# A two-image convolution and attention network on one core: one maximum moved from slot 6 to slot 9, and layer 1's weights, table and diagonals made during layer 0's last projection

## The chip, the core and the metric

The program runs on one core of a Trainium2 chip. The core has a matrix engine (PE, with its weight load PEld), a vector engine (DVE), an activation engine (ACT), a general engine (POOL) and a sync engine (SP) that here only issues DMAs. They run side by side and wait for each other through semaphores. All of them work out of one on-chip memory (SBUF); PE writes its results into eight banks of PSUM. The metric is the device time of one execution in microseconds (us), lower is better.

## The reference, cut to what matters

```python
# x: (2, 256, 64, 64) f32; layer 0 is attention over 4096 tokens, 4 heads of 64 channels
def _L0_conv_ref(x, gn_scale, gn_bias, w_qkv, b_qkv, w_proj, b_proj):
    ...
    qkv = jnp.einsum('oc,bct->bot', w_qkv, xn) + b_qkv[None, :, None]
    q, k, v = jnp.split(qkv_h, 3, axis=1)
    w = jnp.einsum('bct,bcs->bts', q * scale, k * scale)
    w = jax.nn.softmax(w.astype(jnp.float32), axis=-1).astype(qkv.dtype)
    a = jnp.einsum('bts,bcs->bct', w, v).reshape(b, c, t)
    h = jnp.einsum('oc,bct->bot', w_proj, a) + b_proj[None, :, None]
    return (xf + h).reshape(b, c, *spatial)

def _L1_conv_ref(x, ...):
    h = _batchnorm(x, bn1_g, bn1_b)
    qkv = _dw_sep_conv(h, qkv_dw, qkv_pw)      # 3x3 per channel, then 1x1
    ...
    attn = (attn + _rel_pos_bias(rel_table)) * SCALE
    ...
    o = _dw_sep_conv(o, out_dw, out_pw)
```

Layers 2 and 3 (a gate over all tokens, a normalisation by chosen groups of channels) follow and are not touched.

## The kernel before

**Layer 0.** There are 8 pairs of image and head (`HEADS`, `hh`), and for each 8 blocks of 512 queries (`tb`): 64 steps, numbered `g`. A step goes over the 4096 keys in 16 slots `j` of 256 keys. In a slot PE makes the scores (`scores`, L1541, eight instructions into `st`), ACT takes their exponential (L664) into one of four buffers `prob`, and PE weights the values with the exponential of the slot before (`weighted_values`, L1552, into `pvo`). POOL adds the exponentials of slots 0 to 11 (L581, L585), DVE the rest (L934, L938).

The exponential needs the maximum of each row of scores first, so every step also makes, for the step after it, 32 units of coarse scores: a unit is two PE instructions (`unit`, L1522) into one of two PSUM banks `mx`, and a maximum by DVE over that bank (`unit_max`, L914). A unit may start on PE once DVE has taken the unit before the last (`mx_free`). How many units stand in which slot is a table written by hand, `UNITS_IN_SLOT`: its first row serves the 8 steps of the last head, its second the 56 steps in which the next head's queries and keys are made as well. PE puts the first unit of a slot ahead of its scores, the second behind them, and the rest behind the weighted values. In slot 6 (`PROJ_SLOT`) it also makes 512 columns of the next head's queries and keys (`next_parts`, L1512, two pieces of four instructions, with one unit between them, the remaining ones behind). ACT takes their high parts in slot 7 (L612); DVE takes their low parts (`low_parts`, L898, two instructions) in slot 8, behind that slot's maxima and ahead of those of slot 9.

**From layer 0 to layer 1.** After the last step of an image, PE multiplies by `w_proj` in 32 pieces (`project`, L1570) and DVE adds each to the image `X` (`add_out`, L971) and takes its statistics. `layer0_done` is raised after the last of these. SP waits for it and then issues the loads of layer 1: 15 DMAs of weights (`load_weights`) and 8 of the table of relative positions (`load_table`). POOL waits for it too; it then clears the borders of the padded image `H` (L596, L597), makes the 36 diagonal matrices of the depthwise convolutions (L544 to L553, in `later_constants`) and some small constants (L557 to L569). Meanwhile DVE and ACT turn the statistics into a scale and a shift and fill `H` with the normalised image (ACT L703, DVE L1087). PE's first convolution (`convolve`, L1654) waits for the borders, for the 36 diagonals and for five of the eight blocks of `H`; it runs in four chunks of 36 taps and row groups, and when a chunk ends ACT (L713) and DVE copy it out.

The weights, the table and the diagonals lie in the same part of SBUF (`arena`) that layer 0 uses: the weights of layer 1 over keys, table and diagonals over the values and the four buffers `prob`.

## Time and profile before

| | |
|---|---|
| time, median of 3 runs | 3232.75 us (3230.24 to 3233.01) |
| the profiled execution | 3235.02 us, of which 3233.3 us from the first to the last instruction (its span) |
| PE busy | 3041.9 us (94%) |
| DVE busy | 2304.6 us (71%) |
| POOL busy | 1764.1 us (55%) |
| ACT busy | 1447.6 us (45%) |
| layer 0 | up to 2632 us of the span |
| DMA | 24.00 MB of data, and 3.59 MB in a queue that holds instructions |

All rows that follow are of this one execution, in microseconds from its first instruction. A row of the timeline gives a start, a duration, an engine and an operation; several operations in a row on one engine are merged into one row with their count. The bracket behind it is idle time of the engine just before it, and who ended it. The ends of PE's rows are modelled, so two PE rows are best compared by their starts. "issue" means that an engine waited for nothing that the profile can name.

### The profile page before, as it was taken

The page shows a single profiled execution, that of the slowest core. Times are in us where ns is not written, and L with a number is a line of the kernel's source. Part 1 is how long each engine was busy: PE and PEld are TensorE (multiplying, and loading weights), DVE is VectorE, ACT ScalarE, POOL GpSimd, SP SyncE. Part 2 cuts the span into 40 slices and gives each one's busy share as a digit, 9 for nine tenths or more (in the row PEclk, how much of TensorE's full clock was granted, in tenths as well). Part 3 has the DMA queues.
Part 4 walks back from the last instruction along what each step waited for, and adds up shares of the span by engine and source line. Part 5 has one row for each costly group of instructions (what it writes and reads, how often), then busy time and mean ns, then how long its engine had stood idle before and what let it go on. Part 6 is the DMA issues. An engine that isn't in the chain of part 4 may idle for free.

```text
span 3233.3 us, 65845 instructions
## 1 busy us (share of the span) xinstructions
PE 3041.9 (94%) x27966; PEld 2120.1 (66%) x27966; DVE 2304.6 (71%) x3720; ACT 1447.6 (45%) x1719; POOL 1764.1 (55%) x838
## 2 busy tenths in 40 slices
PE   5999999999999999999999999999999969999994
PEld 3566777776777777576777777677788835555454
DVE  6788888877778878768788886788888752434454
ACT  2455555545555555345555554555545512222241
POOL 0577666766667777457766775677777840000000
PEclk9999999999999999999999999999999989999997
DMA  2000000000000000000000000000000040000002
GB/s 118 1 1 1 1 1 1 1 1 1 1 1 1 1 1 1 1 1 1 1 1 1 1 1 1 1 1 1 1 1 1 1 67 2 2 2 12 1 1 104
DMA packets 6643, 28.04 MB, mean 9 GB/s; under 512 B 864, under 2 KB 2272, under 8 KB 4320
## 3 DMA queue, kind: packets, MB, share of 16 engines
q1 hardware_dynamic: 6368, 24.00, 2.5%
q8 instruction: 219, 3.59, 0.5%
q14 instruction: 56, 0.46, 0.0%
HBM read 15.61 MB, written 8.39 MB: 7 GB/s over the span
## 4 chain that ended last, share of the span: by engine, by line
PE 81%; DVE 14%; issue 2%; ACT 1%; POOL 1%; ACTq 0%; POOLq 0%; DVEq 0%
PE st L1541 23%; PE pvo L1552 23%; PE mx L1522 12%; DVE arena L914 8%; PE misc L1512 3%; DVE arena L898 3%; PE st L1654 2%; PE mx L1654 2%; PE st L1673 2%; PE st L1570 2%; PE st L1741 2%; PE mx L1818 1%; PE st L1460 1%; PE mx L1779 1%; PE misc L1561 1%
## 5 line engine op out<-in xcount | busy, mean ns | idle before, releaser
L914 DVE TENSOR_REDUCE arena<-mx 128x1 f32<-128x512 f32 x2048 | 1348.3, 684 | 397.6 <-PE mx L1522 383.4
L585 POOL TENSOR_TENSOR arena<-arena 128x1024 f32<-128x1024 f32 x640 | 1509.1, 2358 | 165.7 <-ACT arena L664 118.8
L664 ACT ACTIVATE arena<-st 128x1024 f32<-128x1024 f32 x1024 | 1048.8, 1024 | 1162.8 <-PE st L1541 1150.6
L1552 PE MATMUL pvo<-arena 128*64 128x256 f32 x8192 | 1113.5, 380 | 5.7 <-ACT arena L664 5.6
L1541 PE MATMUL st<-arena 128*64 128x512 bf16 x8192 | 1117.0, 380 | 0.7 <-ACT arena L646 0.7
L1522 PE MATMUL mx<-arena 128*64 128x512 bf16 x4096 | 831.4, 383 | 45.2 <-DVE arena L914 41.6
L1552 PEld LDWEIGHTS pvo<-arena 128*64 128x64 f32 x8192 | 749.1, 137 | 164.1 <-ACT arena L664 9.9
L1541 PEld LDWEIGHTS st<-arena 128*64 128x64 bf16 x8192 | 641.2, 110 | 209.5 <-issue 2.2
L581 POOL TENSOR_TENSOR arena<-arena 128x1024 f32<-128x1024 f32 x64 | 150.8, 2355 | 686.8 <-ACT arena L664 686.8
L1522 PEld LDWEIGHTS mx<-arena 128*64 128x64 bf16 x4096 | 305.3, 109 | 309.2 <-DVE arena L914 218.6
L938 DVE TENSOR_TENSOR arena<-arena 128x1024 f32<-128x1024 f32 x128 | 159.7, 1248 | 70.3 <-ACT arena L664 69.6
L600 POOL IOTA arena<- 128x256 f32 x1 | 0.3, 346 | 371.6 <-DVE X L1230 371.6
L952 DVE RECIPROCAL misc<-misc 128x128 f32<-128x128 f32 x128 | 121.9, 954 | 2.7 <-PE misc L1561 2.7
L1512 PE MATMUL misc<-X,arena 128*64 128x512 f32 x448 | 122.3, 592 | 0.0
L934 DVE TENSOR_TENSOR arena<-arena 128x1024 f32<-128x1024 f32 x64 | 81.4, 1272 | 55.4 <-ACT arena L664 55.2
L1654 PE MATMUL mx<-arena 32*32 32x512 f32 x1152 | 83.7, 647 | 29.8 <-POOL arena L553 14.4
L898 DVE SCALAR_TENSOR_TENSOR arena<-misc,arena 64x512 bf16<-64x512 f32 x112 | 84.0, 750 | 3.6
L588 POOL TENSOR_TENSOR arena<-arena 128x512 f32<-128x512 f32 x64 | 82.2, 1284 | 5.0
L1654 PE MATMUL pvo<-arena 32*32 32x512 f32 x576 | 83.3, 649 | 0.0
L1654 PE MATMUL misc<-arena 32*32 32x512 f32 x576 | 82.7, 648 | 0.0
L621 ACT ACTIVATE arena<-arena 64x512 bf16<-64x512 bf16 x128 | 80.3, 628 | 3.2
L1654 PE MATMUL st<-arena 32*32 32x512 f32 x2304 | 81.5, 598 | 0.0
(257 smaller groups left out, 2026.0 us busy)
## 6 DMA issues: line engine op xcount, KB each, us to landing
X<-in_x SPq DMA_DIRECT2D x8, 1024.0 KB, 12.5
out<-X SPq DMA_DIRECT2D x8, 1024.0 KB, 9.2
arena<-in_rel_table SPq DMA_DIRECT2D x8, 364.5 KB, 16.4
arena<-in_w_qkv_t SPq DMA_DIRECT2D x1, 768.0 KB, 11.8
arena<-in_w_t SPq DMA_DIRECT2D x2, 288.0 KB, 4.3
arena<-in_w_t SPq DMA_DIRECT2D x1, 384.0 KB, 3.6
arena<-in_w_t SPq DMA_DIRECT2D x2, 192.0 KB, 4.3
arena<-in_w_proj_t SPq DMA_DIRECT2D x1, 256.0 KB, 12.0
```

Of the source, the lines that this page charges most:

```text
L581: pool.tensor_tensor(acc_pool[:, :, :], prob[:, 0, :, :], prob[:, 1, :, :], ALU.add).then_inc(pool_sums, 2)
L585: pool.tensor_tensor(acc_pool[:, :, :], acc_pool[:, :, :], prob[:, j % NBUF, :, :], ALU.add).then_inc(pool_sums, 1)
L664: act.activation(prob[:, j % NBUF, :, :], st[j % 2][:, :, :], ACT.Exp, scale=SCALE0).then_inc(exp_done, 1)
L898: dve.scalar_tensor_tensor(dst, src[half, :], b_qk[half, hh // NH, hh % NH:hh % NH + 1], hi, ALU.add, ALU.subtract).then_inc(lo_done, 1)
L914: dve.tensor_reduce(part_max[:, u % SUBS, u // SUBS:u // SUBS + 1], mx[u % 2][:, :], AX.X, ALU.max).then_inc(mx_free, 1)
L938: dve.tensor_tensor(acc_dve[:, :, :], acc_dve[:, :, :], prob[:, j % NBUF, :, :], ALU.add).then_inc(dve_sums, 1)
L952: dve.reciprocal(inv[:, cols], misc[:, cols]).then_inc(inv_ready, 1)
L1512: last = pe.matmul(misc[cols, :], w_head[:, k, cols], X[:, hh // NH, k, tb * TB:(tb + 1) * TB], start=(k == 0), stop=(k == KT - 1))
L1522: last = pe.matmul(mx[u % 2][half * DH:(half + 1) * DH, :], q_hh[:, q_block(g, u % SUBS * P + half * DH, DH)], k_hl[:, hh % 2, u // SUBS * ...
L1541: last = pe.matmul(st[j % 2][half * DH:(half + 1) * DH, c, :], k_side[:, par, first_key:first_key + DH], q_side[:, q_block(g)], start=(k_s ...
L1552: last = pe.matmul(pvo[half * DH:(half + 1) * DH, 0:QB], v_sb[:, 2 * j + c, h * DH:(h + 1) * DH], prob[:, j % NBUF, c, half * QB:(half + 1 ...
L1654: last = pe.matmul(part[to:to + QR, :], diag[n % 2][src, k, t, :], H[src, k, i * ROWS + dy:(i + 1) * ROWS + dy, dx:dx + IMG], start=(t == ...
```

## The change

The table's second row gets 4 units instead of 5 in slot 6 and 3 instead of 2 in slot 9. SP's wait before the loads of layer 1, and a new wait of POOL, are for the last copy of weighted values (`o_copied`) and the last total of exponentials (`total_ready`) of layer 0. Behind it POOL makes the diagonals; borders and the other constants stay behind `layer0_done`.

```diff
@@ -38,7 +38,7 @@
 UNITS_IN_SLOT = ((0, 2, 3, 2, 2, 2, 3, 3, 3, 3, 3, 3, 3, 0, 0, 0),
-                 (0, 2, 3, 2, 2, 2, 5, 3, 2, 2, 3, 3, 3, 0, 0, 0))
+                 (0, 2, 3, 2, 2, 2, 4, 3, 2, 3, 3, 3, 3, 0, 0, 0))
@@ -510,7 +510,8 @@
-            sp.wait_ge(layer0_done, B)
+            sp.wait_ge(o_copied, HEADS * NTB + 1)
+            sp.wait_ge(total_ready, HEADS * NTB)
             load_weights()
             load_table()
             load_late_weights()
@@ -538,7 +539,7 @@
-            def later_constants():
+            def diagonals():
 
                 pool.wait_ge(consts_ready, CONSTS)
                 pool.tensor_copy(ident32[:, :], ident[:, 0:QR]).then_inc(pool1_chain, 1)
@@ -553,6 +554,7 @@
                             pool.tensor_scalar(diag[n][:, k, t, :], ident32[:, :], col(name, k * 9 + t), 0.0,
                                                ALU.mult, ALU.add).then_inc(diag_ready, 1)
 
+            def later_constants():
                 row0 = (NTB - 1) * TILE_HEADS
@@ -591,6 +593,9 @@
             with pool.Fori(0, B * NH * NTB) as g:
                 sums(g)
 
+            pool.wait_ge(o_copied, HEADS * NTB + 1)
+            pool.wait_ge(total_ready, HEADS * NTB)
+            diagonals()
             pool.wait_ge(layer0_done, B)
```

PE around slot 6 of a step of the first head, before (from the first piece of `next_parts` to the scores of slot 8):

```order
L1512 MATMUL misc<-X,arena 64x512 x2
L1522 MATMUL mx1<-arena 64x512 x2
L1512 MATMUL misc<-X,arena 64x512 x2
L1522 MATMUL mx0<-arena 64x512 x2
L1522 MATMUL mx1<-arena 64x512 x2
L1522 MATMUL mx0<-arena 64x512 x2
L1541 MATMUL st1<-arena 64x512 x8
L1522 MATMUL mx1<-arena 64x512 x2
L1552 MATMUL pvo<-arena 64x256 x4
L1522 MATMUL mx0<-arena 64x512 x2
L1522 MATMUL mx1<-arena 64x512 x2
L1541 MATMUL st0<-arena 64x512 x8
```

The same stretch of PE in the changed kernel, whose lines stand 5 lower from here on:

```order
L1517 MATMUL misc<-X,arena 64x512 x2
L1527 MATMUL mx1<-arena 64x512 x2
L1517 MATMUL misc<-X,arena 64x512 x2
L1527 MATMUL mx0<-arena 64x512 x2
L1527 MATMUL mx1<-arena 64x512 x2
L1546 MATMUL st1<-arena 64x512 x8
L1527 MATMUL mx0<-arena 64x512 x2
L1557 MATMUL pvo<-arena 64x256 x4
L1527 MATMUL mx1<-arena 64x512 x2
L1527 MATMUL mx0<-arena 64x512 x2
L1546 MATMUL st0<-arena 64x512 x8
```

Three units stood in a row between the second piece of `next_parts` and the scores of slot 7; now there are two, and all units up to slot 9 move up by one.

DVE in such a step, before: the maxima of slots 6 to 8, the low parts, the maxima of slot 9 and the first three of slot 10.

```order
L963 TENSOR_TENSOR arena<-arena,misc 64x256
L914 TENSOR_REDUCE arena<-mx 128x1 [waits mx_ready] x10
L898 SCALAR_TENSOR_TENSOR arena<-misc,arena 64x512 [waits hi_done]
L898 SCALAR_TENSOR_TENSOR arena<-misc,arena 64x512
L914 TENSOR_REDUCE arena<-mx 128x1 [waits mx_ready] x5
```

The same in the changed kernel:

```order
L968 TENSOR_TENSOR arena<-arena,misc 64x256
L919 TENSOR_REDUCE arena<-mx 128x1 [waits mx_ready] x9
L903 SCALAR_TENSOR_TENSOR arena<-misc,arena 64x512 [waits hi_done]
L903 SCALAR_TENSOR_TENSOR arena<-misc,arena 64x512
L919 TENSOR_REDUCE arena<-mx 128x1 [waits mx_ready] x6
```

One maximum goes from ahead of the low parts to behind them.

POOL from the end of layer 0's loop, before:

```order
L591 COMPARE_AND_BRANCH
L596 MEMSET arena 128x2x66 [waits layer0_done]
L597 MEMSET arena 128x2x64
L596 MEMSET arena 128x2x66
L597 MEMSET arena 128x2x64
L544 COPY arena<-ident 128x32 [waits consts_ready]
L547 TENSOR_TENSOR arena<-arena,ident 128x32 [waits pool1_chain] x3
L553 TENSOR_SCALAR arena<-arena,vec 128x32 [waits pool1_chain]
L553 TENSOR_SCALAR arena<-arena,vec 128x32 x35
L557 MEMSET arena 128x92
```

POOL from the end of that loop in the changed kernel:

```order
L593 COMPARE_AND_BRANCH
L545 COPY arena<-ident 128x32 [waits consts_ready,total_ready,o_copied]
L548 TENSOR_TENSOR arena<-arena,ident 128x32 [waits pool1_chain] x3
L554 TENSOR_SCALAR arena<-arena,vec 128x32 [waits pool1_chain]
L554 TENSOR_SCALAR arena<-arena,vec 128x32 x35
L601 MEMSET arena 128x2x66 [waits layer0_done]
```

The diagonals stand ahead of the borders now. SP's order of DMAs is the same in both; only the wait ahead of the first load of layer 1 differs.

## Rows read from the trace of the kernel before

**Rows 1.** The page: busy time, share of the span and instructions of each engine.

```profile
PE 3041.9 (94%) x27966; PEld 2120.1 (66%) x27966; DVE 2304.6 (71%) x3720; ACT 1447.6 (45%) x1719; POOL 1764.1 (55%) x838
```

**Rows 2.** Who waited for whom, all of the span: total us, times, longest.

```profile
PE mx L1522 <- DVE arena L914: 41.6, 91, 1.5
```

**Rows 3.** Timeline of PE, slots 6 to 10 of one step (start us, us, what).

```profile
461.65 0.69 PE L1522 MATMUL mx<-arena 128*64 128x512 bf16 x4
462.92 0.41 PE L1522 MATMUL mx<-arena 128*64 128x512 bf16 x2 [0.58 <-DVE arena L914]
463.16 1.03 PE L1541 MATMUL st<-arena 128*64 128x512 bf16 x8
464.02 0.38 PE L1522 MATMUL mx<-arena 128*64 128x512 bf16 x2
...
465.10 0.60 PE L1522 MATMUL mx<-arena 128*64 128x512 bf16 x4
...
468.77 1.03 PE L1552 MATMUL pvo<-arena 128*64 128x256 f32 x8
469.86 0.41 PE L1522 MATMUL mx<-arena 128*64 128x512 bf16 x2
470.10 1.03 PE L1541 MATMUL st<-arena 128*64 128x512 bf16 x8
```

**Rows 4.** Timeline of DVE in the same stretch.

```profile
462.18 1.89 DVE L914 TENSOR_REDUCE arena<-mx 128x1 f32<-128x512 f32 x3 [0.38 <-PE mx L1522]
464.45 0.69 DVE L914 TENSOR_REDUCE arena<-mx 128x1 f32<-128x512 f32 x1 [0.39 <-PE mx L1522]
...
467.55 1.53 DVE L898 SCALAR_TENSOR_TENSOR arena<-misc,arena 64x512 bf16<-64x512 f32 x2
469.11 1.89 DVE L914 TENSOR_REDUCE arena<-mx 128x1 f32<-128x512 f32 x3
```

**Rows 5.** Timeline of ACT there: the high parts, behind slot 7's exponential.

```profile
465.28 1.39 ACT L612 ACTIVATE arena<-misc,arena 64x512 bf16<-64x512 f32 x2
```

**Rows 6.** Timeline of POOL there: the sums of slots 7 to 11.

```profile
465.41 12.13 POOL L585 TENSOR_TENSOR arena<-arena 128x1024 f32<-128x1024 f32 x5 [2.09 <-ACT arena L664]
```

**Rows 7.** Timeline, all engines, from the last projection to the first convolution.

```profile
2604.91 0.69 DVE L947 TENSOR_TENSOR arena<-arena 128x512 f32<-128x512 f32 x1
...
2610.72 20.87 PE L1570 MATMUL st<-arena 128*128 128x512 f32 x48
...
2632.46 0.80 SPq L483 DMA_DIRECT2D arena<-in_w_t  x2
...
2634.48 11.35 POOL L553 TENSOR_SCALAR arena<-arena,vec 128x32 f32<-128x32 f32 x36
...
2636.33 5.75 ACT L703 ACTIVATE arena<-X,arena 128x512 f32<-128x512 f32 x8 [0.92 <-DVE arena L1070]
```

**Rows 8.** The chain that ended last, in order of time: start us, us, what.

```profile
2651.19 9.06 issue
...
2667.31 1.89 issue
```

**Rows 9.** Stretches: busy us (instructions) of the engines, PE's granted clock, DMA share, GB/s.

```profile
2646.00:2651.20 5.20, 5.19 (x100) 1.98 (x100) 3.06 (x7) 0.00 (x0) 5.00 (x8) 0.73 1.06 117
...
2660.20:2666.20 6.00, 5.96 (x109) 2.75 (x118) 0.00 (x0) 0.00 (x0) 0.00 (x0) 0.52 1.03 120
2666.20:2672.80 6.60, 4.71 (x98) 1.72 (x90) 0.00 (x0) 0.00 (x0) 0.00 (x0) 0.74 0.06 8
```

**Rows 10.** Timeline, first and last convolution: PE's start, ACT's copy of their first chunk.

```profile
2645.94 1.11 PE L1654 MATMUL mx<-arena 32*32 32x512 f32 x8 [14.35 <-POOL arena L553]
...
2672.95 1.09 ACT L713 ACTIVATE arena<-mx 128x512 f32<-128x512 f32 x2 [30.87 <-PE mx L1654]
...
2955.63 0.77 PE L1654 MATMUL mx<-arena 32*32 32x512 f32 x8 [2.28 <-DVE arena L1211]
...
2965.92 0.60 ACT L713 ACTIVATE arena<-mx 128x512 f32<-128x512 f32 x1 [13.38 <-PE mx L1654]
```

## The prediction, made before the changed kernel ran

> **What bounds the kernel now.** Start with the busy shares of the page: PE works for 94% of the span [rows 1]. So only two things can move the time: stretches in which PE waits, and stretches in which it runs at a low clock. The list of who waited for whom then names a wait of PE inside layer 0: PE waits for a maximum of DVE 91 times, 41.6 us in all [rows 2]. In the timeline of the 56 steps that the second row of the table serves, one such wait stands at the same place every time, ahead of the first unit of slot 7: from the fourth unit of slot 6 to that unit PE's starts are 1.27 us apart (1.17 to 1.27 over the 56), where two units make 0.43 [rows 3]. The third view is the seam between layer 0 and layer 1. Read it from the end of the projection (2631.6) to ACT's first copy of a convolution result (2672.95) [rows 7, 10]. PE waits for POOL's last diagonal until 2645.94, then runs for 5 us, stands for 9.06 us with nothing that the profile names, runs again, stands for another 1.89 us [rows 8], and for much of the time that it runs its clock is at the lower level, 0.5 [rows 9].
>
> **Part one: the unit that moves from slot 6 to slot 9.** PE's pitches come from the starts in [rows 3]: 0.22 us for a unit with no wait, 0.86 for the scores (463.16 to 464.02), as much for the weighted values. On DVE [rows 4] three maxima in a row take 1.89, one of them 0.69, so they start (1.89 - 0.69) / 2 = 0.60 apart. DVE starts on a unit 0.53 behind PE's start when PE comes out of a long run (461.65 to 462.18), 0.43 behind it after a wait (464.02 to 464.45). PE starts a unit 0.05 after the maximum that it waits for: the fourth maximum of slot 6 ends at 462.18 + 0.69 = 462.87, and PE goes on at 462.92.
>
> Before, three units stand in a row ahead of the scores of slot 7, on two banks, and the third waits for that maximum. Now there are two: 461.65 and 461.87, and the scores start at 462.08 instead of 463.16, which is 1.08 earlier with one unit less behind PE. In the count of units the gain is 1.27 - 0.43 = 0.84. From there I follow both engines by the pitches. The units of slot 7 start at 461.87, 462.95 and 464.03, those of slot 8 at 464.25 and 465.33, those of slot 9 at 466.41 and 467.49, and the third of slot 9 would start at 468.56. DVE takes them at 462.78, 463.48, 464.56, 465.16 and, for the last of slot 8, 465.33 + 0.53 = 465.86, done at 466.55. Then come the low parts, 1.53 [rows 4], until 468.10. They need the high parts: ACT ended those at 465.28 + 1.39 = 466.67 [rows 5], which the earlier scores move by 1.08 to 465.6, so they are in time. The first maximum of slot 9 starts at 468.13 and ends at 468.82, and PE's third unit of slot 9 starts at 468.87, 0.3 late. The second ends 0.60 later, 469.42, and the first unit of slot 10 starts at 469.47 instead of 469.09, 0.38 late. The scores of slot 10 follow 0.24 behind it (as 469.86 to 470.10 [rows 3]): 469.71. Before they started at 470.10, with the same number of units done. The gain of a step is 0.39, say 0.40: 0.84 removed, and some 0.45 given back in slots 9 and 10, where a wait of 0.23 (468.77 + 0.86 = 469.63 against 469.86) becomes two of 0.3 and 0.4. Behind slot 10 the table is as it was, and so is the rest.
>
> POOL doesn't get in the way: its sums of slots 7 to 11 begin once the exponential of slot 7 is there, after 2.09 us of idle time, and it ends at 477.54 [rows 6]; all that it needs comes 0.4 to 1.1 earlier, and it had 2.09 to spare.
>
> The bounds: with 0.43 in place of 0.53 as the way from PE to DVE the low parts start 0.1 earlier, and the step gains 0.49. Below, three units in a row (the second of slot 7, the first and second of slot 8) find their bank freed only 0.02 to 0.03 ahead of their start; if each came 0.1 late, the step gained 0.1. I take 0.40, as the measured waits have moved by a few hundredths from step to step, and 0.30 to 0.49 as what goes with the forecast: 56 x 0.40 = **22.4 us** (17 to 27).
>
> **Part two: the seam.** DVE's last total is there at 2604.91 + 0.69 = 2605.6 [rows 7], ACT's last copy before that. So SP and POOL start at 2605.7 instead of 2632.5, 26.8 us earlier.
>
> POOL's chain of diagonals, 36 x 0.315 = 11.35 us plus 1.3 for the identity, is over at about 2618.5, under the projection, which lasts on PE until 2610.72 + 20.87 = 2631.6 [rows 7]. That is its cover, and 13 us are left of it. What is late next? PE's convolution waits for five of eight blocks of `H`; ACT fills them from 2636.33, 5.75 / 8 = 0.72 each, so the fifth is there at 2639.9 [rows 7]. The borders take under 1 us behind `layer0_done`. So the convolution starts at 2640.0 instead of 2645.94: **5.9 us**.
>
> The 23 DMAs of SP kept the DMA engines full from 2632.46 to 2666 (share 1.03 and more [rows 9]), some 33.7 us. Started at 2605.7 they end at 2639.4, ahead of the convolution. Both stops of 9.06 and 1.89 us lie in or right behind that stretch, while PE had work, and it had got through 100 matmuls and as many loads before the first, and some 130 of each between the two [rows 9]. I read them as PE waiting for its next instructions, which come through the same DMA engines. The other convolutions, with idle DMA engines, show none. That is how I price the first chunk: before it took from 2645.94 to 2672.95, 27.0 us; the last convolution, which also falls to clock 0.5 for 3 us near its start, took from 2955.63 to 2965.92, 10.3 us [rows 10]. With the start at 2640.0 ACT's first copy comes at 2650.3 instead of 2672.95, **22.6 us** earlier: 5.9 of start, 10.95 of stops, and 5.8 of low clock after the stops. PE still stands for 8.4 us ahead of the convolution (2631.6 to 2640.0), so one start at the low clock stays. It cost 1.5 us in the last convolution; in the restart at 2660.2 the clock stayed at 0.52 over 6 us [rows 9], which would be 3 us: 21 to 22.7 us.
>
> The new wait on SP holds up only its own loads. On POOL the diagonals and borders are behind the new wait, and both are early. During the projection DVE's adds read PSUM and one operand of SBUF, as the low parts do, which kept 1.53 for two beside a busy POOL [rows 4, 6]: no charge.
>
> What the loads may do is starve the engines during the projection. PE runs 48 matmuls and as many loads of weights in 20.87 us there [rows 7], with the waits some 6 instructions per us; in the convolution it took 100 matmuls and 100 loads in 5.2 us [rows 9], six times the rate, and a stop came only after 200. At the slower rate 200 instructions last 30 us, longer than any stop seen. I take nothing, and 10 us as the upper bound, the stop of [rows 8].
>
> The Trainium skill, Runtime: NRT & Kernel Launch, section Instruction fetch mechanics, says that a PE can hold 128 KiB, 2048 instructions, of its program, refilled in blocks of 256, and that crossing a block is mostly hidden. The trace doesn't agree with the first number: PE stopped after some 200. By the page the two stops would have another cause and stay; that is the second rival below.
>
> **The sum.** The profiled execution took 3235.02 us, and 3235.02 - 22.4 - 22.6 = 3190.0. It was 2.3 us above the median, 3232.75; against that: 3232.75 - 45.0 = 3187.7, with 3182 to 3195 as this case's own range (27 + 22.7 removed at one end, 17 + 21 at the other).
>
> **The rivals.**
>
> 1. The loads starve PE or DVE during the projection. For it: the same DMA queue is full for 33.7 us, now under the 26 us of projection that are left, and a block of instructions must arrive in it. Against it: the rate, above. Price 5 to 10 us: 3193 to 3198. Chance 0.09.
>
> 2. The two stops aren't the loads' doing and stay with their low clock: the seam gives only the earlier start, 5.9 us. For it: the second stop lies where the DMA share had fallen to 0.06 [rows 9]. 3232.75 - 22.4 - 5.9 = 3204.4. Chance 0.07.
>
> 3. The unit comes back in full. The three narrow units of slots 7 and 8 each slip by 0.1, which delays the low parts and both waits behind them: 56 x 0.1 = 5.6 or less. 3232.75 - 22.6 - 5.6 = 3204.5, and 3210 for nothing at all. Chance 0.10.
>
> 4. Slower than before. The low parts, now expected 1 us earlier than before, wait for ACT's high parts, and two units of PE instead of one queue behind them. For it: the wait is there in the code, and ACT ends the high parts only 1.0 us ahead of DVE in my chain. If ACT is x later than 466.55, both waits of slots 9 and 10 grow by x; the step loses from x = 0.4, and the whole from 0.4 + 22.6 / 56 = 0.8, at which ACT would end them at 467.35, 0.7 later than it did before with later scores. At x = 1.0 the time is 3232.75 - 22.6 + 56 x 0.6 = 3243.8. Against it: nothing ahead of ACT there gets later. Chance 0.03.
>
> **How the numbers follow.** The forecast has 0.71, and its time is the prediction: 3187.7. Its range 3182 to 3195 with rival 1 and the low ends of rivals 2 and 3 makes 3181.5 to 3204.5. All cases but the fourth are faster by over 0.2% (6.5 us, about what a measurement of this kernel can tell from no change): 0.96 faster, 0.02 within 0.2%, for mixtures of rivals that just cancel, 0.02 slower.
>
> **What would show it.** In the profile after: in the 56 steps the scores of slot 7 start 0.43 behind slot 6's fourth unit, and the period of a step falls by 0.4 us; PE's waits for maxima move to the third unit of slot 9 and the first of slot 10. At the seam SP's first load is issued as soon as the last total is made, POOL's diagonals end long before the projection, the convolution starts 8.4 us after the projection's last matmul, released by ACT's fill, there is no stop of 9 us in it, and its first chunk takes 10 to 12 us. The prediction is wrong if the projection ends later than 2631.6 - 22.4 = 2609.2, if a stop without a name stays in the first convolution, or if the step's period doesn't fall.

## The result, and the profile after

| | before | changed |
|---|---|---|
| time, median | 3232.14 us (3230.24 to 3233.01, 4 runs) | 3194.57 us (3190.03 to 3197.95, 4 runs) |
| ratio and its 95% interval | | 0.9884 (0.9867 to 0.9901) |
| profiled execution, span | 3235.02, 3233.3 us | 3195.48, 3193.8 us |

The changed kernel is 37.6 us faster, of 45.0 us forecast. The time lies 6.9 us above the predicted 3187.7 and inside the range. Four more runs of the same kernel (below, after_again) gave 3190.89; all eight have a median of 3192.3, about 40 us faster. One run of e2 below, of 3317.37 us at a mean granted clock of 0.938 where its others have 0.986 to 0.988, is left out of that kernel's time and ratio.

The page of the changed kernel, busy time of each engine, beside [rows 1]:

```profile
PE 3041.3 (95%) x27966; PEld 2230.1 (70%) x27966; DVE 2304.2 (72%) x3720; ACT 1447.9 (45%) x1719; POOL 1760.7 (55%) x838
```

PE does the same work in the same busy time in a span that is 39.5 us shorter: what went is idle time and no work. The waits, beside [rows 2] (total us, times, longest):

```profile
PE mx L1527 <- DVE arena L919: 19.5, 91, 0.9
```

It is still 91 waits, but they are shorter: 19.5 us in place of 41.6, and the longest 0.9 in place of 1.5. One step of the timeline of PE shows where they went (beside [rows 3]; start us, us, what; the bracket is idle time and who ended it):

```profile
457.34 0.69 PE L1527 MATMUL mx<-arena 128*64 128x512 bf16 x4
457.78 1.12 PE L1546 MATMUL st<-arena 128*64 128x512 bf16 x8
...
463.39 1.12 PE L1557 MATMUL pvo<-arena 128*64 128x256 f32 x8
464.57 0.41 PE L1527 MATMUL mx<-arena 128*64 128x512 bf16 x2
...
465.16 0.41 PE L1527 MATMUL mx<-arena 128*64 128x512 bf16 x2 [0.19 <-DVE arena L919]
465.40 1.03 PE L1546 MATMUL st<-arena 128*64 128x512 bf16 x8
```

The scores of slot 7 start 0.44 behind the third and fourth unit of slot 6, with no wait ahead of them. The third unit of slot 9 starts at 464.57, 7.23 behind the fourth unit of slot 6's row, and the scores of slot 10 at 465.40, 8.06 behind it; before, the latter took 470.10 - 461.65 = 8.45. DVE and ACT in that step, beside [rows 4, 5]:

```profile
459.99 1.39 ACT L617 ACTIVATE arena<-misc,arena 64x512 bf16<-64x512 f32 x2
...
462.26 1.53 DVE L903 SCALAR_TENSOR_TENSOR arena<-misc,arena 64x512 bf16<-64x512 f32 x2
463.82 2.48 DVE L919 TENSOR_REDUCE arena<-mx 128x1 f32<-128x512 f32 x4
```

The high parts end at 461.38, 0.9 ahead of the low parts; the low parts are followed by four maxima instead of three. Among the 56 steps there are two kinds of different length; the period falls from 38.43 to 38.05 us in the one and from 37.91 to 37.53 in the other, 0.385 a step before rounding.

The seam, in the timeline of all engines, beside [rows 7, 10]:

```profile
2579.14 1.97 PE L1557 MATMUL pvo<-arena 128*64 128x256 f32 x8 [2.20 <-ACT arena L669]
...
2581.04 9.27 PE L1575 MATMUL st<-arena 128*128 128x512 f32 x16
...
2582.00 0.69 DVE L952 TENSOR_TENSOR arena<-arena 128x512 f32<-128x512 f32 x1
...
2582.78 0.80 SPq L483 DMA_DIRECT2D arena<-in_w_t  x2
...
2584.22 9.45 POOL L554 TENSOR_SCALAR arena<-arena,vec 128x32 f32<-128x32 f32 x36
...
2590.83 20.87 PE L1575 MATMUL st<-arena 128*128 128x512 f32 x48
...
2616.08 1.04 POOL L571 TENSOR_SCALAR_AFFINE_SELECT arena<-arena 64x1024 f32<-64x1024 f32 x1
2616.26 0.88 DVE L1075 TENSOR_TENSOR arena<-vec,arena 128x2 f32<-128x2 f32 x1
...
2617.18 5.76 ACT L708 ACTIVATE arena<-X,arena 128x512 f32<-128x512 f32 x8 [1.66 <-DVE arena L1075]
2617.18 5.25 DVE L1092 TENSOR_SCALAR arena<-X,arena 128x512 f32<-128x512 f32 x8
...
2621.20 1.11 PE L1659 MATMUL mx<-arena 32*32 32x512 f32 x8 [9.51 <-DVE arena L1092]
...
2632.32 0.60 ACT L718 ACTIVATE arena<-mx 128x512 f32<-128x512 f32 x1 [9.39 <-PE mx L1659]
```

SP's first load is issued 0.1 us behind the last total. The diagonals end at 2593.67, 18 us ahead of the projection. The convolution waits 9.51 us, now for DVE's fill of `H`, and its first chunk takes 2632.32 - 2621.20 = 11.12 us with no stop in it. Three stretches of this seam, beside [rows 9] (start and end; length in us; busy us and instructions of PE, its weight loads, DVE, ACT, POOL; PE's granted clock, DMA share, GB/s):

```profile
2578.80:2585.80 7.00, 6.66 (x14) 2.81 (x15) 4.47 (x5) 1.95 (x3) 3.88 (x12) 0.53 0.29 94
2584.00:2616.00 32.00, 27.69 (x65) 11.57 (x64) 25.30 (x40) 0.29 (x1) 12.91 (x48) 0.98 1.05 163
2621.20:2626.20 5.00, 5.00 (x96) 2.14 (x97) 4.73 (x15) 1.73 (x3) 0.00 (x0) 0.50 0.00 0
```

The DMA engines are full through the projection (share 1.05) and idle when the convolution starts. The clock is at its lower level, 1.2 GHz, for most of 7 us at the projection's start and over the convolution's first 5 us.

### The profile page after: what moved, and what is told of

Read it like the earlier page. It is cut to its first block, busy times and chain, and to the rows that moved or that the text cites. A ratio compares the mean times of both kernels' runs of the same rounds, so it can differ in the third digit from the quotient of the medians.

```text
span 3193.8 us, 65847 instructions
## 1 busy us (share of the span) xinstructions
PE 3041.3 (95%) x27966; PEld 2230.1 (70%) x27966; DVE 2304.2 (72%) x3720; ACT 1447.9 (45%) x1719; POOL 1760.7 (55%) x838
## 4 chain that ended last, share of the span: by engine, by line
PE 82%; DVE 14%; issue 2%; ACT 1%; POOL 0%; ACTq 0%; POOLq 0%; DVEq 0%
PE st L1546 24%; PE pvo L1557 23%; PE mx L1527 12%; DVE arena L919 8%; PE misc L1517 3%; DVE arena L903 3%; PE st L1659 2%; PE st L1575 2%; PE st L1678 2%; PE st L1746 2%; PE mx L1659 2%; PE mx L1823 1%; PE st L1465 1%; PE mx L1784 1%; PE misc L1566 1%
## 5 line engine op out<-in xcount | busy, mean ns | idle before, releaser
L919 DVE TENSOR_REDUCE arena<-mx 128x1 f32<-128x512 f32 x2048 | 1348.3, 684 | 375.0 <-PE mx L1527 360.5
L1557 PE MATMUL pvo<-arena 128*64 128x256 f32 x8192 | 1128.1, 380 | 5.6 <-ACT arena L669 5.6
L1546 PE MATMUL st<-arena 128*64 128x512 bf16 x8192 | 1130.8, 380 | 0.7 <-ACT arena L651 0.7
L1557 PEld LDWEIGHTS pvo<-arena 128*64 128x64 f32 x8192 | 799.6, 137 | 115.9 <-ACT arena L669 9.9
L1527 PE MATMUL mx<-arena 128*64 128x512 bf16 x4096 | 854.7, 382 | 23.1 <-DVE arena L919 19.5
L1546 PEld LDWEIGHTS st<-arena 128*64 128x64 bf16 x8192 | 697.7, 110 | 161.4 <-issue 2.4
L1527 PEld LDWEIGHTS mx<-arena 128*64 128x64 bf16 x4096 | 319.2, 109 | 274.6 <-DVE arena L919 202.6
## 6 DMA issues: line engine op xcount, KB each, us to landing
arena<-in_rel_table SPq DMA_DIRECT2D x8, 364.5 KB, 17.8
```

The costliest lines, as they stand in the source:

```text
L919: dve.tensor_reduce(part_max[:, u % SUBS, u // SUBS:u // SUBS + 1], mx[u % 2][:, :], AX.X, ALU.max).then_inc(mx_free, 1)
L1527: last = pe.matmul(mx[u % 2][half * DH:(half + 1) * DH, :], q_hh[:, q_block(g, u % SUBS * P + half * DH, DH)], k_hl[:, hh % 2, u // SUBS * ...
L1546: last = pe.matmul(st[j % 2][half * DH:(half + 1) * DH, c, :], k_side[:, par, first_key:first_key + DH], q_side[:, q_block(g)], start=(k_s ...
L1557: last = pe.matmul(pvo[half * DH:(half + 1) * DH, 0:QB], v_sb[:, 2 * j + c, h * DH:(h + 1) * DH], prob[:, j % NBUF, c, half * QB:(half + 1 ...
```

## The experiments

The theory: the step gives about 22 us. The stops of [rows 8], in which PE issues nothing and waits for nothing that the profile names, come from full DMA engines, so the early loads remove them, and the early diagonals only bring the start forward. The rivals: the stops belong to PE's program and stay wherever the loads are; or the diagonals bring the gain. Lines in the rows below differ by a few from kernel to kernel. "First chunk" is the time from PE's first instruction of the convolution to ACT's first copy out of it; "seam" is the time from the start of the last weighted values of layer 0 to that copy.

**e1: the table of units alone**, on the kernel before.

```diff
-                 (0, 2, 3, 2, 2, 2, 5, 3, 2, 2, 3, 3, 3, 0, 0, 0))
+                 (0, 2, 3, 2, 2, 2, 4, 3, 2, 3, 3, 3, 3, 0, 0, 0))
```

> The table's change alone, on the kernel before (SP, POOL as before). Theory: a step gives 0.39 us and nothing else depends on it, so 56 x 0.39 = 21.8 us: 3210 us, the seam between the layers as long as before (70.9 us from the last weighted values of layer 0 to the first copy of a convolution result). Rival: what the seam gained less than forecast (17.7 us instead of 22.6) is an effect of the table's shift on the clock at the start of the projection; then the seam here is 2 to 3 us longer than before and the time is 3213 us.

Measured: 3209.3 us, ratio 0.9928 (0.9915 to 0.9941), 23.5 us faster than the 3232.8 of before. The interval of such a difference is about 4 us to either side, here and below. A stop in the first convolution is there, from the chain that ended last:

```profile
2634.94 8.71 issue
```

**e2: the seam alone**, the changed kernel with the old row of the table.

```diff
-                 (0, 2, 3, 2, 2, 2, 4, 3, 2, 3, 3, 3, 3, 0, 0, 0))
+                 (0, 2, 3, 2, 2, 2, 5, 3, 2, 2, 3, 3, 3, 0, 0, 0))
```

> The loads and the diagonals moved, the table as before. Theory: the two parts add, so this gives what is left of 37.6 us: about 16 us, 3216 us; the convolution has no stop without a name; PE starts it 9.5 us behind the projection, released by DVE's fill. Rival: the parts share something (the clock at the projection's start); then the projection starts at full clock here and the gain is 19 us or more, 3213 us.

Measured: 3214.44 us in five runs, ratio 0.9945 (0.9931 to 0.9958), which is 17.8 us faster (18.4 by the medians), and no stop. 23.5 + 17.8 = 41.3, against 41.65 for the whole change in after_again: within the intervals the two parts add up, and no help or hindrance between them shows. The seam is the part that falls short of its 22.6.

**e3: of the seam, the early loads alone.** POOL makes the diagonals late again.

```diff
-            pool.wait_ge(o_copied, HEADS * NTB + 1)
-            pool.wait_ge(total_ready, HEADS * NTB)
-            diagonals()
             pool.wait_ge(layer0_done, B)
...
+            diagonals()
             later_constants()
```

> The loads moved, the diagonals made behind the borders as before, the table as before. Theory (stops are instructions that wait for full DMA engines): the convolution starts 14.3 us behind the projection as before, but has no stop and one start at the low clock: 10.95 us of stops and 3 to 6 us of low clock are gone, 3216 to 3218 us. Rival (the first convolution stops by itself, since its code is new): both stops are there, 3232 us.

Measured: 3222.22 us, ratio 0.9965 (0.9952 to 0.9978), 10.6 us faster, less than I had expected. There is no stop, and PE starts the convolution no earlier than before, released by the diagonals. The first chunk took 10.2 us.

```profile
2649.64 1.11 PE L1657 MATMUL mx<-arena 32*32 32x512 f32 x8 [14.87 <-POOL arena L554]
```

**e4: of the seam, the early diagonals alone.** SP waits for `layer0_done` again.

```diff
-            sp.wait_ge(o_copied, HEADS * NTB + 1)
-            sp.wait_ge(total_ready, HEADS * NTB)
+            sp.wait_ge(layer0_done, B)
             load_weights()
```

> The table and SP's wait as before, only the diagonals moved. The convolution starts 8.4 to 9.5 us behind the projection instead of 14.4, in the middle of the loads. Theory: the stop is there (8 to 14 us) since the engines are full for longer than the convolution's first instructions last; the earlier start gives 5 us at most and the longer stop may take it back: 3227 to 3232 us. Rival (the diagonals carry the seam's gain): 3222 us or less.

Measured: 3232.42 us, ratio 1.0001 (0.9992 to 1.0011). PE starts 5 us sooner behind the projection (9.51 us of idle time in place of 14.35) and wins nothing. The timeline of PE:

```profile
2640.77 1.10 PE L1658 MATMUL mx<-arena 32*32 32x512 f32 x8 [9.51 <-DVE arena L1091]
```

and the chain that ended last:

```profile
2650.36 7.93 issue
...
2664.55 4.72 issue
```

That is 12.65 us of stops, where before has 10.95 and the two other traces with the old seam 8.42 (before_again) and 8.71 (e1). The second stop lies behind ACT's first copy, so the seam alone, 60.45 us, doesn't show it. Two stretches show the first stop with PE's clock still at the higher level at its start and nothing at work but the DMA engines (columns as above):

```profile
2646.00:2650.30 4.30, 4.30 (x132) 2.72 (x126) 2.07 (x7) 0.00 (x0) 0.00 (x0) 1.00 1.06 117
2650.40:2658.20 7.80, 0.00 (x0) 0.00 (x0) 0.00 (x0) 0.00 (x0) 0.00 (x0) 0.82 1.04 121
```

So an earlier start of the convolution is worth nothing that these runs can tell while the table is being loaded, and together with the early loads it is worth 17.8 - 10.6 = 7.2 us. That is a difference of two differences; in the traces PE's wait falls by 14.87 - 9.51 = 5.4 us from e3 to e2.

**e5: the kernel before, with the table's load held back** until ACT has copied the whole of its half of the first convolution (`z_by_act`, eight copies). The weights are loaded where they were.

```diff
             load_weights()
+            sp.wait_ge(z_by_act, z_ready(0))
             load_table()
```

> The kernel before with one change: the 8 loads of the relative table wait until the first convolution has been copied out; weights and diagonals at the old place. The DMA engines are then full for some 10 us only, ahead of the convolution. Theory (full DMA engines): no stop in the first convolution, 10.95 us of stops and 3 to 6 us of low clock gone, 3216 to 3218 us; the table lands behind the convolution while PE makes the queries, whose instructions are long, so no new stop. Rival (new code): both stops stay, 3232 us, or more if the table comes late for the keys.

Measured: 3219.84 us, ratio 0.996 (0.9945 to 0.9974), 13 us faster with every start in the seam where it was. No stop; the first chunk took 10.33 us. PE's start, and then three stretches: with the weights' load, in the first chunk, and when the table comes:

```profile
2646.77 1.10 PE L1655 MATMUL mx<-arena 32*32 32x512 f32 x8 [14.54 <-POOL arena L554]
```

```profile
2640.00:2645.00 5.00, 0.00 (x0) 0.00 (x0) 1.80 (x6) 2.78 (x4) 5.00 (x18) 0.50 0.67 161
...
2650.00:2660.00 10.00, 10.00 (x322) 7.42 (x307) 1.29 (x2) 1.20 (x2) 2.71 (x3) 0.99 0.01 3
...
2690.00:2700.00 10.00, 10.00 (x27) 3.63 (x26) 4.65 (x26) 4.47 (x9) 0.00 (x0) 1.00 1.06 114
```

PE goes through 322 matmuls in 10 us without a stop when the DMA share is 0.01. When the table does come, from 2690 on, PE issues 27 long matmuls in 10 us and doesn't stop although the share is 1.06. This is the cleanest single test: the same kernel and the same PE program, and only the time of the table's load is changed.

**before_again and after_again: both kernels as they are**, to see how much one trace differs from another.

> The kernel before once more, for a second trace. Theory: one trace of it was not typical. Projection's start: five of six traces so far ran it at the low clock (first 16 pieces 8.8 to 9.3 us), the trace of before didn't (7.1); and its first chunk of the convolution, 27.0 us, was the longest (21.5 with the table's change alone). So here the first 16 pieces take about 9, and the first chunk 21 to 27 us, with at least one stop of about 9 us. Rival: it was typical; 7.1 and 27.0 again.

> The changed kernel once more, for a second trace and five more times. Theory: 3191 to 3197 us; the seam again has no stop, PE starts the convolution 9.5 us behind the projection and is released by DVE's fill. Rival (the missing stops were luck): a stop of some us.

Measured: before_again 3229.46 us in one run; after_again 3190.89 us (3190.12 to 3199.0, 4 runs), ratio 0.9879 (0.9861 to 0.9898). The trace of before_again has one stop, not two:

```profile
2655.96 8.42 issue
```

Its first chunk took 21.34 us, where [rows 10] give 27.01, and the first 16 matmuls of its last projection 8.83 us, where the first trace of before has 7.13. In after_again these were 7.13 where the changed kernel's first trace has 9.27. The same code thus differs by 6 us in the one place and by 2 in the other.

**e6: all loads of layer 1 in the second half of the projection**, in the changed kernel.

```diff
             sp.wait_ge(total_ready, HEADS * NTB)
+            sp.wait_ge(y_added, B * N_PROJ - N_PROJ // 2)
             load_weights()
```

> The changed kernel, but SP starts the loads only after half of the projection's adds, some 14 us later: the DMA engines are then full until about 8 us into the first convolution. Theory (a stop is PE waiting for its instructions behind full DMA engines): one stop in the first convolution that ends when the engines come free or before, 3 to 9 us, time 3197 to 3203 us. Rival (the loads only need to start ahead of the convolution): no stop, 3194 us.

Measured: 3200.02 us, ratio 0.9899 (0.9883 to 0.9914). The loads now reach some 14 us into the convolution, further than the 8 that I had expected. The convolution stops once, for 6.23 us; the first chunk takes 20.03 us. Its chain, and the stretches around the stop:

```profile
2628.74 6.23 issue
```

```profile
2624.00:2628.00 4.00, 4.00 (x138) 3.03 (x130) 0.01 (x1) 0.00 (x0) 0.00 (x0) 1.00 1.06 117
2628.00:2632.00 4.00, 0.74 (x28) 0.00 (x0) 0.00 (x0) 0.00 (x0) 0.00 (x0) 1.00 0.94 105
2632.00:2636.00 4.00, 1.03 (x32) 0.46 (x33) 0.00 (x0) 0.00 (x0) 0.00 (x0) 0.75 0.03 3
```

The stop ends at 2634.97, 2 to 3 us after the share has fallen. That is what [rows 9] showed behind 2666.20, and what the prediction's second rival leaned on. It is no evidence against the loads: what PE waits for there is read below, in the part on the stops.

**e7: POOL's constants behind the fill of `H`**, in the changed kernel.

```diff
+            pool.wait_ge(h_by_dve, NTB)
             later_constants()
```

> The changed kernel, and POOL makes its small constants only when DVE has filled its half of H. Theory (POOL's four selects of 1.04 us, which now fall on DVE's last scale and fill, hold them up on a port that both use): DVE's L1075 takes 0.16 instead of 0.88 us, its fill of eight 3.8 instead of 5.25, PE is released by ACT's fill 8.4 us behind the projection instead of 9.5: 1.1 us less, 3193 us at best and hardly to be told from the changed kernel by time, but in the trace. Rival (DMA traffic slows DVE): 0.88 and 5.25 stay.

Measured: 3193.29 us, ratio 0.9876 (0.9859 to 0.9892), no difference from the changed kernel that these runs can tell. The trace does show DVE free of POOL there, in the timeline:

```profile
2612.56 0.16 DVE L1076 TENSOR_TENSOR arena<-vec,arena 128x2 f32<-128x2 f32 x1
...
2612.76 3.74 DVE L1093 TENSOR_SCALAR arena<-X,arena 128x512 f32<-128x512 f32 x8
...
2616.65 1.11 PE L1660 MATMUL mx<-arena 32*32 32x512 f32 x8 [8.61 <-DVE arena L1093]
```

The last add of the shift takes 0.16 us, where it took 0.88 beside POOL's select of 1.04, the fill 3.74 instead of 5.25, and PE starts 0.9 sooner (8.61 us of idle time in place of 9.51). It is still DVE's fill that releases it, and not ACT's as I had expected. What is left of the 0.9 in the end is below what can be measured.

**e8: PE kept busy** through its two waits, in the changed kernel: products that nothing uses ahead of the last weighted values, and more ahead of the convolution. The kernel does work that the reference hasn't.

```diff
+                    if b == B - 1:
+                        for _ in range(4):
+                            pe.matmul(bank[4][:, :], ones[:, :], X[:, 0, 0, 0:TB], start=True, stop=True)
                     weighted_values(g, NPAIR - 1)
...
+                    for _ in range(20):
+                        pe.matmul(bank[4][:, :], ones[:, :], X[:, 0, 0, 0:TB], start=True, stop=True)
                     pe.wait_ge(border_ready, 4)
```

> The changed kernel, and PE multiplies ones by a piece of X into a free bank where it would wait: 4 times ahead of the last weighted values of layer 0, and 20 times between projection and first convolution. The products aren't used. Theory (both low clocks are PE's own idle time): the projection's first 16 pieces take 7.1 instead of 9.3 us, the convolution's first chunk 8.8 to 9 instead of 11.1 us: 3 to 4.5 us less, 3190 us. Rival (the clock falls there for another reason, or the extra work delays the first tap): no gain, 3195 us, or a loss of 1 to 2 us.

Measured: 3199.11 us, ratio 0.9896 (0.9879 to 0.9912), some 7 us slower than the changed kernel. I had sized it wrongly: each product is two instructions of 0.43 us. In the timeline of PE:

```profile
2575.68 3.70 PE L1624 MATMUL mx<-X,ones 128*128 128x512 f32 x8
...
2580.32 7.13 PE L1575 MATMUL st<-arena 128*128 128x512 f32 x16
...
2608.67 16.90 PE L1755 MATMUL mx<-X,ones 128*128 128x512 f32 x39
```

With it the convolution starts 17.1 us behind the projection instead of 9.5, which costs more than the clock gives back. But the clock stays at 1.00, the first chunk takes 8.81 us instead of 10.6 to 11.1, and the low clock at the convolution's start thus costs about 2 us.

**e9: the fifth unit of slot 6 in slot 1 instead of slot 9.**

```diff
-                 (0, 2, 3, 2, 2, 2, 4, 3, 2, 3, 3, 3, 3, 0, 0, 0))
+                 (0, 3, 3, 2, 2, 2, 4, 3, 2, 2, 3, 3, 3, 0, 0, 0))
```

> The changed kernel, but the unit that left slot 6 stands in slot 1 and not in slot 9. Followed by the same pitches: in slot 1 DVE comes from the last totals of the step before, so the first unit of slot 2 waits 0.37 us; slots 9 and 10 have their old wait of 0.23 alone. The step gains 0.84 - 0.37 = 0.47 us against the kernel before instead of 0.39: 56 x 0.08 = 4.5 us below the changed kernel, 3189 us. Rival (the wait in slot 1 is longer, since all 32 maxima then hang on the last totals, which wait for POOL): the step gains less than 0.39 us, 3195 us or more.

Measured: 3186.17 us (3184.33 to 3186.45), ratio 0.9853 (0.9839 to 0.9866). The period is 37.92 and 37.40 us, 0.13 below that of the changed kernel and 0.51 below before. PE's waits for maxima of L919 in the whole span:

```profile
PE mx L1527 <- DVE arena L919: 9.3, 35, 1.5
```

9.3 us in 35 waits, where the changed kernel has 19.5 in 91: the 56 waits in slots 9 and 10 are gone.

**e10: e9, e7 and a shorter e8** (2 products, and 8) together.

> The changed kernel with the unit in slot 1, POOL's small constants behind DVE's fill, and PE kept busy by products that aren't used: 2 ahead of the last weighted values, 8 ahead of the first convolution (each product is two instructions of 0.43 us, so 1.7 and 6.9 us, inside the waits of 2.2 and 8.6 us). Theory: against the changed kernel 4.5 us for the slot, 1.1 for the fill, 2.3 for the first chunk (8.8 instead of 11.1 us), and the low clock at the projection's start, 2 to 3 us where it falls, is gone: 3184 to 3187 us, and a narrower spread of times. Rival (the kept clock costs as much as it gives, as with twice the products): 3189 us.

Measured: 3184.07 us (3180.03 to 3184.61), ratio 0.9845 (0.9831 to 0.9859): the fastest of all. In the timelines of PE and ACT:

```profile
2600.89 7.03 PE L1756 MATMUL mx<-X,ones 128*128 128x512 f32 x16
2609.66 0.66 PE L1663 MATMUL mx<-arena 32*32 32x512 f32 x8 [1.75 <-DVE arena L1093]
...
2618.45 1.24 ACT L719 ACTIVATE arena<-mx 128x512 f32<-128x512 f32 x2 [6.92 <-PE mx L1663]
```

The added work fits into the wait and leaves 1.75 us of it, and the first chunk takes 8.79 us. The seam is 46.93 us, 4.3 less than the 51.26 of e9, but from the first copy to the end of the span this trace is 3 us longer (563.95 against 560.89), and the medians differ by 2 us with intervals that overlap. In the 150 us behind the copy the mean granted clock is 0.98, 0.99 and 0.98 in the traces of e7, e8 and e10, and 1.00 in e9's and the changed kernel's two; but e3 and e5 have 0.98 there as well. Why it differs was not tried.

## Why the prediction was right, and where its size was off

The seams of all traces side by side, in us. "Values to 16" goes from the start of the last weighted values to the first instruction behind the projection's first 16 matmuls; the 48 that follow took 20.87 us in every trace.

| trace | values to 16 | PE's wait before the convolution | first chunk | seam |
|---|---|---|---|---|
| before | 8.08 | 14.35, POOL | 27.01 | 70.89 |
| before_again | 9.77 | 14.78, POOL | 21.34 | 67.34 |
| e1 (table only) | 11.05 | 14.16, POOL | 21.54 | 68.20 |
| e5 (table's load late) | 9.78 | 14.54, POOL | 10.33 | 56.10 |
| e3 (loads only) | 11.01 | 14.87, POOL | 10.20 | 57.53 |
| e4 (diagonals only) | 8.08 | 9.51, DVE | 21.41 | 60.45 |
| e6 (loads half late) | 9.78 | 9.51, DVE | 20.03 | 60.77 |
| e2 (seam only) | 9.78 | 9.51, DVE | 11.10 | 51.83 |
| changed | 11.10 | 9.51, DVE | 11.12 | 53.18 |
| after_again | 8.08 | 9.52, DVE | 10.65 | 49.70 |
| e9 | 9.72 | 9.51, DVE | 10.58 | 51.26 |
| e7 (constants behind the fill) | 8.08 | 8.61, DVE | 11.13 | 49.27 |
| e8 (PE kept busy) | 8.08 | none | 8.81 | 55.43 |
| e10 | 8.08 | 1.75, DVE | 8.79 | 46.93 |

**The step: right.** The prediction chained the starts of both engines and said a gain of 0.40 a step, 22.4 us. The period fell by 0.385, 56 x 0.385 = 21.6, and the table alone gave 23.5. The places were right too: the third unit of slot 9 was to start 468.87 - 461.65 = 7.22 behind the fourth of slot 6 and did at 7.23; the scores of slot 10 at 8.06 and did at 8.06. The low parts were in time, with 0.9 us between ACT's end and DVE's start. The third rival (the unit comes back in full) and the fourth (the low parts wait) did not happen.

**The stops: right.** The early loads removed them: there is no stop in any trace whose loads are over by 1.5 us into the convolution at the latest, or come behind it (the changed kernel, after_again, e2, e3, e5, e7 to e10), and there is at least one wherever they reach 14 to 26 us into it (before, before_again, e1, e4, e6). The second rival falls with e5.

What the stopped engine waits for can be read from the DMA queues. Beside the data queue the trace has one of 219 packets of 16 KB each, called "instruction". PE has 55,932 matmuls and weight loads in the span, so a packet stands for 55,932 / 219 = 255 of them: this is PE's program, a block at a time. Around the first stop of before, the DMA view of 2656.5 to 2658.5 has one such packet (queue, packets, MB, share of 16 engines, so 0.058 x 16 x 2.0 = 1.86 us):

```profile
q1 hardware_dynamic: 98, 0.24, 98.5%
q8 instruction: 1, 0.02, 5.8%
```

The view of 2588.3 to 2656.5 has none. The seven stops of the five traces, by such packets ("since the last block" counts PE's matmuls and weight loads between the starts of two packets):

| stop | block starts, took | since the last block | stop ends behind the block's end |
|---|---|---|---|
| before, 9.06 | 2656.53, 1.86 | 514 | 1.86 |
| before, 1.89 | 2665.90, 1.88 | 201 | 1.42 |
| before_again, 8.42 | 2661.15, 1.70 | 525 | 1.53 |
| e1, 8.71 | 2640.27, 1.84 | 485 | 1.54 |
| e4, 7.93 | 2655.12, 1.72 | 501 | 1.45 |
| e4, 4.72 | 2666.19, 1.79 | 255 | 1.29 |
| e6, 6.23 | 2631.98, 1.62 | 497 | 1.37 |

Every stop ends 1.3 to 1.9 us after a block has come in. Each first stop comes when PE has used up nearly two blocks with none coming; in the traces without a stop that count never passes 375 from the projection on. And between its two stops PE gets through one block and no more, 128 matmuls and 128 loads in before:

```profile
2660.20:2667.30 7.10, 7.06 (x128) 2.95 (x128) 0.00 (x0) 0.00 (x0) 0.00 (x0) 0.60 0.92 106
```

In e4 it is 127 and 128. Where the DMA engines have nothing else to do, a block comes every 4 us or so in the convolution: in e5, e3, e7, the changed kernel and after_again the first one behind PE's start comes after 5.0 to 5.3 us, in the five traces with stops after 10.6 to 14.7. (In e2, e8, e9 and e10 it falls 0.9 to 3.3 us behind the start.) So the reading of the prediction, PE waiting for instructions that come late through full DMA engines, is what the trace shows. Its figure of some 200 instructions is wrong: these are the ones since the convolution's start, while the last block had come at 2588.26, ahead of the projection. The figure of 2048 that the Trainium skill gives (Runtime: NRT & Kernel Launch, Instruction fetch mechanics) is not borne out by any stop here: PE ran dry some 500 instructions after the last block had started.

**The projection beside the loads: right.** Its 48 last matmuls took 20.87 us before and after, at a DMA share of 1.05. The first rival did not happen. The prediction's 30 us for 200 instructions leaned on the figure that was wrong, but the rate that it argued with holds: in the changed kernel one block comes in during the load, at 2605.77, 287 instructions behind the last, and PE doesn't stop.

**The seam's size: the term that was off.** The prediction put 22.6 us there, and e2 gave 17.8. By the table, the three traces with the old seam and the old loads (before, before_again, e1) have a mean seam of 68.8 us, the four with the new one (e2, changed, after_again, e9) 51.5: 17.3 us, so 5.3 are missing. They lie in two terms.

- The first chunk, forecast as 27.0 - 10.3 = 16.7 us. The means are 23.3 and 10.9, so it gave 12.4: 4.3 us too few. What failed is the term "before it took from 2645.94 to 2672.95, 27.0 us": one trace stood for the kernel, and two others have 21.3 and 21.5, without the second stop of 1.89 us. The stretch after, at 10.6 to 11.1, was a little longer than the 10.3 taken from the last convolution.
- The start of the convolution, forecast 5.9 us earlier. PE's wait fell from 14.4 to 9.5, 4.9 us. The sentence "the borders take under 1 us behind `layer0_done`" was true and not enough: behind the borders POOL goes on to its small constants, now right beside the scale and the fill, where before it made diagonals. The last add of the shift waits for POOL's select, so the fill starts 5.48 us behind the projection (2611.70 to 2617.18) and not 4.74 (2631.59 to 2636.33), and the convolution starts 4.02 behind the fill's start, not the 3.6 that I took from ACT's pace. The profile names DVE's fill as the releaser, not ACT's; it took 5.25 us instead of 3.78. e7, in which POOL waits until DVE's fill is done, brings 0.9 back.

The prediction also gave the profiled execution's excess over the median, 2.3 us, to neither side. The table suggests what some of it is: that trace had the longest seam of all, 2.7 and 3.6 us above its two likes. And the low end of the prediction's range, 3182, is 3183 by its own terms (3232.75 - 27 - 22.7); nothing hangs on it.

**The first result, 3194.57, against all eight runs, 3192.3.** Its trace had the low clock at the projection's start (11.10 us in "values to 16" against 8.08 in after_again). That is not the change's doing. Both kinds of seam show 8.08 in some traces and up to 11.1 in others: 8.08, 9.77 and 11.05 in the old seam, 11.10, 8.08, 9.78 and 9.72 in the new one, with means of 9.6 and 9.7. The wait of 2.20 us ahead of the last weighted values is in all of these. In e8, where PE works in it, the 16 matmuls took 7.13 us.

Mean seam and step together: 17.3 + 22.7 (the earlier start of the last weighted values, from the means of two and three traces) = 40.0, against 40 measured with all runs. The start comes forward by 1 us more than the 21.6 of the period; no run says why.

**What stays open.** Why e3 gave 10.6 us and e5, with the same first chunk, 13: the intervals overlap, and e3's trace had the low clock at the projection's start. Why a block of instructions is late by 5 us in one trace and by over 9 in another, beside the same loads. And what gives back 3 us behind the first copy in e10.

## What to carry to other kernels

Before a bulk load is put beside dense short matmuls, look at what the engine issues per microsecond there, and at the queue that carries its instructions: the same full DMA engines cost the projection nothing, with two matmuls a microsecond, and the convolution, with 20 to 30 and so a block of instructions every 4 us, up to 12.65 us of stops. A constant made earlier is worth something only once the next thing that is late has gone too (the diagonals alone: nothing; behind the early loads: 7.2 us). A unit taken from one crowded slot should be followed to the place where it lands, by the starts of both engines; and a stretch that is priced at over 20 us deserves a second trace of the same kernel before it goes into a sum.

## What the hardware showed that I had not expected

- PE's instructions come as packets of 16 KB, 255 matmuls and loads each, through the DMA engines that carry the data, and it stopped when two of them were used up. A stop outlasts the load: it ends 1.3 to 1.9 us behind the packet, in e6 2 to 3 us after the DMA share had fallen.
- An earlier start under a full DMA gives more stops and no more work: 5 us of earlier start in e4 gave 12.65 us of stops, where the three traces with the old start have 8.42 to 10.95, at the same total time.
- The same code at the same place gets different clocks: the first 16 matmuls of the projection took anything from 7.13 to 9.27 us behind the same wait of 2.2 us. With PE kept busy the granted clock stayed at 1.00, as in this stretch of e10 over the convolution's first chunk, where the changed kernel has 0.50 for 5 us:

```profile
2609.60:2618.50 8.90, 8.84 (x286) 5.94 (x297) 5.89 (x12) 1.98 (x4) 6.80 (x10) 1.00 0.04 7
```

- POOL and DVE hold each other up where both work from SBUF: a two-column add of DVE took 0.88 us beside a select of POOL of 1.04, and 0.16 without one, and POOL's 36 diagonals took 11.2 to 11.9 us beside DVE's fill and 9.4 to 9.5 during the projection. In e7 the wait moves to another pair, an operation of 0.17 us in the changed kernel's trace:

```profile
2618.48 1.05 DVE L1084 TENSOR_SCALAR arena<-arena 128x8 f32<-128x8 f32 x1
```

The Trainium skill, SBUF — State Buffer, section Who interferes with whom, says that DVE and GpSimd share one pair of ports under an exclusive lock. The short add that lasts until POOL's select has ended (2617.14 against 2617.12) agrees with it.
